# The spectral branch in pieces between the convolution units, the half convolutions behind them, the upsampling in quarters

## The chip, the cores and the metric

One core of a Trainium2 chip runs the whole program. The metric is the device time in microseconds, the median of several executions. TensorE (PE) multiplies; VectorE (DVE), ScalarE (ACT) and GpSimd (POOL) do the element-wise work; SyncE (SP) issues the DMAs.

## What is computed

Two layers on x of (4, 256, 64, 64) in fp32. Layer 0 is full self-attention over the 4096 pixels of an image plus a residual. Layer 1 splits the 256 channels; x1 is the lower half, x2 the upper:

```python
q_l = conv2d(x1, wq, bq, pad=1) * BNS
k_l = conv2d(x1, wk, bk, pad=1) * BNS
v_l = conv2d(x1, wv, bv, pad=1) * BNS
q_h = spectral_transform(x2, w_st1, w_stfu, w_st2) * BNS
k_h = conv2d(x2, wk2, bk2, stride=2, pad=1) * BNS
v_h = conv2d(x2, wv2, bv2, stride=2, pad=1) * BNS
attn_h = channel_attn(q_h, k_h, v_h, temperature)
attn_l = channel_attn(q_l, k_l, v_l, temperature)
attn_h = upsample2x_align(attn_h)
return conv2d(jnp.concatenate([attn_h, attn_l], axis=1), w_out, b_out)
```

The spectral transform is: mean over 2x2, 1x1 convolution, relu, a real 2-D Fourier transform of 32x32, a 1x1 convolution with relu that mixes real and imaginary parts, the inverse transform, the sum with its own input, and a last 1x1 convolution.

## The kernel before, in words

The four images run one after another. An image has these stages:

1. **Projection and attention** (some 530 us): q, k and v, then eight groups of 512 queries. The change touches only when GpSimd transforms the rows for the next stage beside the last groups.
2. **Units** (98 us). The three 3x3 convolutions of x1 are made by a row transform. GpSimd (`transform`) turns the rows of a window into six transformed planes, in a high and a low fp32r half. There are four windows of 16 rows and three units for each: queries and keys of half the window, values, queries and keys of the other half. A unit is three parts (`unit_part`) into the three PSUM banks of `SETS[u % 2]`, each part two products of 9 matmuls ("three": high times high, high times low, low times high). VectorE's `head` combines the parts into the output rows; for query-key units its `tail`, with ScalarE's `tail_squares` and `tail_unit`, normalizes the keys and splits keys and queries, and TensorE's `low_gram` adds the unit to the channel-attention gram two units later.
3. **Spectral branch and half convolutions** (L516 on in TensorE's program): the spectral branch is a chain of ten steps on TensorE; each is copied or split by ScalarE (and VectorE's `sp_split` for the low half) into `ring`, `stage` or `resid`, and is followed by the next. Between the steps stand pieces of the stride-2 convolutions `v_conv` and `k_conv` into banks 7 and 6. Step 1 waits `d_in`, the DMA of the transform matrices and the stride-2 weights from DRAM (`load_d`, `d_store`).
4. **End**: VectorE adds the inverse transform to its input and splits it (L1255, `sp_z`), TensorE makes the last 1x1 convolution, the gram of the half-resolution branch is taken, and `chain(b, 1, ...)` on VectorE and ScalarE makes the softmax with which the output weights are folded (`fold_weights`, L502; `f_lo`). VectorE's `up_step` upsamples the whole of v in nine steps, the first eight of them between the spectral splits; GpSimd makes the odd rows (L1471, L1474) and an addition of the even ones (L1477). ScalarE copies `up_hi` (L888) and VectorE subtracts `up_lo` in four quarters. The output is made in four chunks of 1024 pixels, four banks each; ScalarE evacuates them (L898, `r_out`) and SyncE stores them and reloads the image buffer for the next image.

The order of each engine is written out by hand, one in-order stream for each, joined by counting semaphores: `sp_ps` (a spectral result lies in PSUM), `sp_hi`, `sp_lo` (its high and low half are in SBUF), `sp_f` (a plain copy is), `t_h`, `t_l` (split keys and queries), `head_d` (steps of `head`), `cv_ps`, `cv_out` (half convolution done, evacuated), `up_d`, `up_rest`, `up_h`, `up_l` (upsampling by VectorE, by GpSimd, its high and low halves), `r_ps`, `r_out` (output chunk in PSUM, evacuated). An instruction that waits holds all that is behind it on its engine.

L311 to L313 are the three matmuls of `three`, L317 a transpose, L905 VectorE's low half (`sub`), L351 the first projection of an image.

Of the kernel before, what the change touches and what calls it, by code (L numbers as in the profile page):

```python
# [74 lines left out]
HEAD = 7  # L75
COPY_NO = [sum(1 if x[0] == "qk" else 2 for x in UNITS[:u]) for u in range(NUNIT + 1)]
# [14 lines left out]
def build(nc, x, weights, weights2, consts, brow, d_store, out):  # L91
    ctx = ExitStack()
    with ctx:
# [53 lines left out]
        H2, L2 = (z[:, D0:D0 + 8 * GW].rearrange("p (t c) -> p t c", c=GW) for z in (vhi, vlo))  # L147
        fold = {0: (qmax[:, 0:C], qmax[:, C:2 * C]),
                1: (vhi[:, D0 + 8 * GW:D0 + 8 * GW + C], vlo[:, D0 + 8 * GW:D0 + 8 * GW + C])}
# [4 lines left out]
        t_win = [[qk[:, w * T_WIN + a * T_ONE:w * T_WIN + (a + 1) * T_ONE].rearrange("p (m h z) -> p m h z", m=6, h=2)  # L154
                  for a in range(2)] for w in range(2)]
        H1, L1 = (qk[:, 2 * T_WIN + a * 4 * GW:2 * T_WIN + (a + 1) * 4 * GW].rearrange("p (t c) -> p t c", c=GW) for a in range(2))
# [12 lines left out]
        OUT_BANKS = (0, 1, 4, 7)  # L169
# [28 lines left out]
        UP_STEPS = 9  # L198
# [12 lines left out]
        d_x = up_room[:, 0:HH * K].rearrange("p (y x) -> p y x", x=K)  # L211
        d_y = up_room[:, 0:K * W].rearrange("p (y x) -> p y x", x=W)
        row = lambda w_: w_.unsqueeze(1).to_broadcast([P, HH, K])
        col = lambda w_: w_.unsqueeze(2).to_broadcast([P, K, W])
# [12 lines left out]
        def freq(dst):  # L227

            d, s = [], []
            for bank, k0, n in ((0, 0, 8), (1, 8, 8), (2, 16, 1)):  # L230
                v = ps[:, bank, 0:n * 64].rearrange("p (k r y) -> p k r y", r=2, y=HH)
                for r in range(2):
                    d.append(dst[64 * r:64 * (r + 1), k0 * 32:(k0 + n) * 32].rearrange("p (k y) -> p k y", y=HH))
                    s.append(v[64 * r:64 * (r + 1), :, r, :])
            return d, s

        def ky_tiles(dst):

            return ([dst[:, 0:512], dst[:, 512:1024], dst[0:32, 1024:1280]],
                    [ps[:, 2, :], ps[:, 3, :], ps[0:32, 4, 0:256]])  # L240
# [3 lines left out]
        def _(sp):  # L244
# [63 lines left out]
        def _(pe):  # L308
# [147 lines left out]
            def unit_part(b, u, part):  # L456

                kind, w, i = UNITS[u]
                bank = SETS[u % 2][part]
                t_h_, t_l_ = t_win[w % 2]  # L460
                for half, m in enumerate(((1, 3), (2, 4), (0, 5))[part]):
                    if kind == "qk":
                        o = ps[:, bank, half * GW:(half + 1) * GW]
                        if m == 1:
                            pe.matmul(o, sel[0:64, :], bias_qk[0:64, :], start=True, stop=False)
                        for dx in range(3):
                            x_h, x_l = (z[:, m, i, 2 * dx:2 * dx + P] for z in (t_h_, t_l_))
                            c = slice(W_L + m * U_P + dx * TAP, W_L + m * U_P + dx * TAP + GW)
                            last = three(o, x_h, x_l, whi[:, c], wlo[:, c], dx == 0 and m != 1, dx == 2)
                    else:  # L470
                        o = ps[:, bank, half * GW:(half + 1) * GW].rearrange("p (h z) -> p h z", h=2)
                        for dx in range(3):
                            x_h, x_l = (z[:, m, :, 2 * dx:2 * dx + P] for z in (t_h_, t_l_))
                            c = slice(W_L + m * U_P + dx * TAP + GW, W_L + m * U_P + dx * TAP + GW + P)
                            last = three(o, whi[:, c], wlo[:, c], x_h, x_l, dx == 0, dx == 2)
                last.then_inc(u_ps, 1)
# [10 lines left out]
            def gram(hi, lo, n, first, last):  # L487

                for i in range(n):
                    m = three(ps[:, 5, 0:GW], hi[:, i, P:GW], lo[:, i, P:GW], hi[:, i, :], lo[:, i, :],  # L490
                              first and i == 0, last and i == n - 1)
                return m

            def low_gram(b, n):

                pe.wait_ge(t_l, b * 20 + 2 * n + 2)
                gram(H1, L1, 4, n == 0, n == 7).then_inc(g_ps, 1)
# [14 lines left out]
            with pe.Fori(0, B) as b:  # L512

                for s in range(2):
                    pe.wait_ge(r_out, b * 16 + (1 if s == 0 else 3))
                    project(b, 0, s, True)  # L516
# [22 lines left out]
                for u in range(NUNIT):  # L539
                    unit_begin(b, u)  # L540
                    unit_part(b, u, 0)
                    if u >= 2 and UNITS[u - 2][0] == "qk":
                        low_gram(b, QK_NO[u - 2])
                    unit_part(b, u, 1)
                    unit_part(b, u, 2)

                lo0 = b * 7
                nine = lambda k: slice(k, k + P)
                pe.wait_ge(pool_lo, b + 1)
                pe.wait_ge(d_in, b * 32 + 32)  # L550
# [1011 lines left out]
```

## Time and profile before

| | us |
|---|---|
| median of 3 runs | 3020.07 (3018.13 to 3020.53) |
| the profiled execution | 3023.51 |
| its span | 3021.6 |
| TensorE busy | 2878.2 (95%) |
| VectorE busy | 2116.4 (70%) |
| ScalarE busy | 1545.7 (51%) |
| GpSimd busy | 615.8 (20%) |

The mean granted clock of TensorE is 0.978. The chain that ended last is TensorE for 82% of the span and VectorE for 9%. A row of the profile names line, engine, operation and tiles. Busy times of TensorE are modelled at their ends and overlap by up to the pipeline's depth, so the distance from start to start is the cost of a matmul in a row of them.

### The profile page before, as it was taken

How to read it: one execution, taken by the hardware profiler on the slowest of the kernel's cores; microseconds unless marked ns; L12 is line 12 of the kernel's file. 1: busy time of each engine (PE TensorE's matmuls, PEld its weight loads, DVE VectorE, ACT ScalarE, POOL GpSimd, SP SyncE). 2: the span in 40 equal slices, each digit the busy share in tenths (PEclk: the TensorE clock that was granted, in tenths of full speed). 3: DMA queues.
4: the chain of work that ended last, by engine and by line, in shares of the span. 5: the costliest groups of instructions: out<-in, count | busy, mean ns of one | idle time of the engine just before them, and what ended most of it. 6: DMA issues, size and time to landing. Idle time of an engine off the chain costs nothing.

```text
span 3021.6 us, 58616 instructions
## 1 busy us (share of the span) xinstructions
PE 2878.2 (95%) x20372; PEld 2678.2 (89%) x20372; DVE 2116.4 (70%) x3439; ACT 1545.7 (51%) x2762; POOL 615.8 (20%) x742
## 2 busy tenths in 40 slices
PE   6999999998899999999889999999988999999997
PEld 5899999996799999999779999999967999999996
DVE  5677777686667777768667777767766777776775
ACT  4555555524555555552455555554245555555434
POOL 2344001451200000145120000024412000002531
PEclk9999999999999999999899999999989999999998
DMA  2200000100300000010020000001011000000101
GB/s 74 78 12 8 0 0 0 54 1 1 112 1 0 0 0 0 0 54 1 19 94 1 0 0 0 0 0 54 1 54 60 1 0 0 0 0 0 54 2 56
DMA packets 22771, 59.92 MB, mean 20 GB/s; under 512 B 1890, under 2 KB 4196, under 8 KB 21348
## 3 DMA queue, kind: packets, MB, share of 16 engines
q1 hardware_dynamic: 22628, 58.14, 5.4%
q8 instruction: 74, 1.21, 0.2%
q14 instruction: 69, 0.57, 0.1%
HBM read 37.36 MB, written 20.77 MB: 19 GB/s over the span
## 4 chain that ended last, share of the span: by engine, by line
PE 82%; DVE 9%; issue 5%; ACT 2%; DMA 1%; DVEq 0%; ACTq 0%; SPq 0%
PE ps L399 16%; PE ps L401 16%; PE ps L400 16%; PE ps L323 8%; PE ps L330 7%; PE ps L311 6%; PE ps L312 5%; PE ps L313 5%; DVE vlo L905 1%; DVE ring L905 1%; DVE mx L935 1%; PE ps L441 1%; DVE qk L905 1%; PE ps L336 1%; DVE image L1042 1%
## 5 line engine op out<-in xcount | busy, mean ns | idle before, releaser
L905 DVE TENSOR_TENSOR ring<-ps,ring 128x512 fp32r<-128x512 f32 (+1 forms) x1076 | 737.6, 686 | 641.2 <-ACT ps L766 568.0
L399 PE MATMUL ps<-vhi,ring 128*128 128x258 f32 x4096 | 1161.4, 284 | 0.8
L401 PE MATMUL ps<-vhi,ring 128*128 128x258 f32 x4096 | 1157.6, 283 | 0.0
L400 PE MATMUL ps<-vlo,ring 128*128 128x256 f32 x4096 | 1153.5, 282 | 0.0
L765 ACT ACTIVATE ring<-ps 128x512 fp32r<-128x512 f32 x1024 | 612.4, 598 | 846.0 <-PE ps L323 846.0
L400 PEld LDWEIGHTS ps<-vlo,ring 128*128 128x128 f32 x4096 | 776.5, 190 | 44.8
L399 PEld LDWEIGHTS ps<-vhi,ring 128*128 128x128 f32 x4096 | 777.4, 190 | 36.4 <-DVE stage L1003 6.5
L401 PEld LDWEIGHTS ps<-vhi,ring 128*128 128x128 f32 x4096 | 777.0, 190 | 0.0
L766 ACT ACTIVATE ps<-ps 128x512 f32<-128x512 f32 x1024 | 608.1, 594 | 0.0
L929 DVE TENSOR_REDUCE mx<-ps 128x1 f32<-128x512 f32 x896 | 591.3, 681 | 1.8 <-PE ps L330 1.7
L323 PE MATMUL ps<-qk 128*128 (+1 forms) x1024 | 414.1, 405 | 8.6 <-DVE ring L905 6.2
L330 PE MATMUL ps<-qk,qmax 96*128 96x512 f32 x896 | 318.7, 396 | 0.0
L1289 POOL CAST qmax<-qk 96x512 fp32r (+1 forms) x28 | 17.1, 611 | 1383.7 <-PE ps L385 1357.4
L323 PEld LDWEIGHTS ps<-qk 128*128 128x128 f32 x1024 | 195.5, 191 | 22.9 <-DVE ring L905 9.1
L311 PE MATMUL ps<-whi,qk 128*128 128x256 f32 x576 | 167.3, 290 | 0.0
L312 PE MATMUL ps<-wlo,qk 128*128 128x256 f32 x576 | 163.8, 284 | 0.0
L313 PE MATMUL ps<-whi,qk 128*128 128x256 f32 x576 | 163.4, 284 | 0.0
L330 PEld LDWEIGHTS ps<-qk,qmax 96*128 96x128 f32 x896 | 154.2, 189 | 0.0
L718 ACT ACTIVATE image<-image 128x512 f32<-128x512 f32 x32 | 20.2, 633 | 191.5 <-DVE image L1045 191.5
L311 PEld LDWEIGHTS ps<-whi,qk 128*128 128x128 f32 x576 | 110.8, 192 | 4.1
L312 PEld LDWEIGHTS ps<-wlo,qk 128*128 128x128 f32 x576 | 110.7, 192 | 0.0
L313 PEld LDWEIGHTS ps<-whi,qk 128*128 128x128 f32 x576 | 110.6, 192 | 0.0
(230 smaller groups left out, 4132.2 us busy)
## 6 DMA issues: line engine op xcount, KB each, us to landing
image<-x SPq DMA_DIRECT2D x32, 512.0 KB, 5.2
out<-stage SPq DMA_DIRECT2D x64, 256.0 KB, 4.4
vhi<-d_store SPq DMA_DIRECT2D x4, 1952.0 KB, 8.8
vlo<-d_store SPq DMA_DIRECT2D x4, 1952.0 KB, 13.1
stage<-weights SPq DMA_DIRECT2D x4, 488.0 KB, 3.4
d_store<-whi SPq DMA_DIRECT2D x1, 1952.0 KB, 6.1
d_store<-wlo SPq DMA_DIRECT2D x1, 1952.0 KB, 12.3
stage<-weights SPq DMA_DIRECT2D x6, 288.0 KB, 3.0
```

What stands on the lines that cost most here:

```text
L311: pe.matmul(o, w_hi_ap, x_hi_ap, start=start, stop=False)
L312: pe.matmul(o, w_hi_ap, x_lo_ap, start=False, stop=False)
L313: return pe.matmul(o, w_lo_ap, x_hi_ap, start=False, stop=stop)
L323: pe.matmul(ps[:, 4 + t % 2, :], k_st[:, t * P:(t + 1) * P], q_st[:, bass.ds(group * CHUNK, CHUNK)], start=True, stop=True).then_inc(s_rea ...
L330: pe.matmul(ps[:, 6 + i % 2, :], qmax[0:96, qt * P:(qt + 1) * P], k_st[0:96, jc * CHUNK:(jc + 1) * CHUNK], start=True, stop=True).then_inc ...
L399: pe.matmul(ps[:, qt, 0:VC], hi, vhi_t[:, t, :], start=(t == 0), stop=False)
L400: pe.matmul(ps[:, qt, 0:C], hi, vlo_t[:, t, :], start=False, stop=False)
L401: last = pe.matmul(ps[:, qt, 0:VC], lo, vhi_t[:, t, :], start=False, stop=(t == NT - 1))
L765: act.activation(prob[:, t % 4, 0, :], ps[:, 4 + t % 2, :], ACT.Exp)
L766: act.activation(ps[:, 4 + t % 2, :], ps[:, 4 + t % 2, :], ACT.Exp).then_inc(p_full, 1)
L905: return dve.tensor_tensor(o, a, f(b_), ALU.subtract)
L929: dve.tensor_reduce(mx_t[:, i // NCH, i % NCH:i % NCH + 1], ps[:, 6 + i % 2, :], AX.X, ALU.max).then_inc(m_free, 1)
```

## The change

**TensorE.** `unit_part` is cut into halves. Spectral work is renumbered into 24 pieces that fit one PSUM bank (7); two stand in each of units 1 to 11, after half 1 and after half 4. Each piece waits for what ScalarE or VectorE make of the piece before it. Pieces 23 and 24 (the last transform, banks 2 and 7) and the half convolutions, keys first, stand behind the units. The second v convolution stands behind the gram of the half-resolution branch. Output banks are 0, 1, 6 and 4.

**ScalarE and VectorE** handle piece by piece, in `spectral` and `spectral_lo`, between the steps of `head` and `tail`. `tail` now normalizes the keys before it splits the queries, and the split of the keys is a step of its own (`tail_unit`) behind the odd piece's split.

**Upsampling.** VectorE makes each quarter whole (`up_quarter`, ten counts each) with its low split behind it; GpSimd only makes the odd rows of each quarter. ScalarE's copies of quarters 2 and 3 stand in the output loop, ahead of the evacuations of chunks 0 and 1.

**GpSimd** transforms window 0 one group earlier, and window 1 in the last attention group; the layout of `qk` and of `H2`, `L2` is moved for that. **SyncE** waits for the low splits before it reloads a chunk of the image.

```diff
+SP_UNIT = 1
+FLOAT = (1, 2, 5, 6, 12, 13, 14, 18, 19, 20)
+SPLIT = (3, 4, 7, 8, 9, 10, 11, 15, 16, 17, 21, 22)
...
-        OUT_BANKS = (0, 1, 4, 7)
+        OUT_BANKS = (0, 1, 6, 4)
+        SP_BANK = 7
...
-                with sp.Fori(0, NCH // 2) as c2:
+                for c2 in range(NCH // 2):
                     store(b, c2)
+                    sp.wait_ge(up_l, b * 4 + min(2 * c2 + 2, 4))
+                    apart(sp)
                     load(b + 1, c2)
...
+            def spectral(b, k):
+
+                if k > 1:
+                    if k - 1 in FLOAT:
+                        pe.wait_ge(sp_f, b * NF + F_NO(k - 1))
+                    elif k - 1 in SPLIT:
+                        pe.wait_ge(sp_lo, b * NS + S_NO(k - 1))
...
+                    if k == 1:
+                        pe.wait_ge(pool_lo, b + 1)
+                        pe.wait_ge(d_in, b * 32 + 32)
...
                 for u in range(NUNIT):
                     unit_begin(b, u)
...
+                    for j in range(6):
+                        unit_half(b, u, j)
+                        if j == 1 and u >= 2 and UNITS[u - 2][0] == "qk":
+                            low_gram(b, QK_NO[u - 2])
+                        if j in (1, 4) and u >= SP_UNIT:
+                            spectral(b, 2 * (u - SP_UNIT) + (1 if j == 1 else 2))
...
+                half_conv(ps[:, 0, :], 0, 0, range(0, 4))
...
+                spectral(b, 23)
+                half_conv(ps[:, 0, :], 0, 0, range(4, 9)).then_inc(cv_ps, 1)
+                low_gram(b, QK_NO[NUNIT - 1])
+                spectral(b, 24)
+                half_conv(ps[:, 1, :], 0, 1, range(0, 3))
+                pe.wait_ge(cv_out, b * 4 + 1)
+                transposes(ps[:, 0, :], kbuf[0], QT).then_inc(t_ps, 1)
+                half_conv(ps[:, 1, :], 0, 1, range(3, 9)).then_inc(cv_ps, 1)
...
+                half_conv(ps[:, 2, :], 9 * P, 0, range(9)).then_inc(cv_ps, 1)
+                for h in range(HCH):
+                    pe.wait_ge(t_l, b * 20 + 18 + 2 * h)
+                    last = gram(H2[h], L2[h], h == 0, h == 1)
+                last.then_inc(g_ps, 1)
+                half_conv(ps[:, 7, :], 9 * P, 1, range(9)).then_inc(cv_ps, 1)
...
+                evac(v_h[:, 0:CHUNK], 2, bscaled[:, 4:5], b * 4 + 3)
                 chain(b, 1, 0)
                 act.activation(stat[:, 7:8], ident[:, 0:1], ACT.Exp)
...
+                evac(v_h[:, CHUNK:2 * CHUNK], 7, bscaled[:, 4:5], b * 4 + 4)
...
+                chain(b, 1, 1)
+                up_high(0)
+                chain(b, 1, 2)
+                up_high(1)
+                for c2 in range(NCH // 2):
+                    if c2 < 2:
+                        up_high(c2 + 2)
                     for s in range(4):
                         act.wait_ge(r_ps, b * 16 + c2 * 4 + (s + 1))
...
+                up_quarter(b, 0)
                 for step in range(4):
                     chain(b, 1, step)
...
+                up_lo_quarter(b, 0)
+                chain(b, 1, 4)
+                for q in range(1, 4):
+                    up_quarter(b, q)
+                    up_lo_quarter(b, q)
...
+                for w in range(2):
+                    for h in range(2):
+                        after = ((6 * NT, 7 * NT), (7 * NT + 14, 7 * NT + 26))[w][h]
+                        pool.wait_ge(s_ready, b * (NCH * NT) + after)
+                        apart(pool)
+                        zero_edges(w, h)
+                        transform(b, w, h, stage[:, 1088:1088 + T_SC] if w == 0 else image[:, 0:T_SC])
```

## Rows read from the trace of the kernel before

**Rows 1.** Busy time in stretches: stretch, length, engines, PEclk, DMA share, GB/s

```profile
core 0: us, PE busy (x) PEld busy (x) DVE busy (x) ACT busy (x) POOL busy (x), PEclk, DMA share, GB/s
1327.73:1426.03 98.30, 93.27 (x741) 90.68 (x741) 84.74 (x136) 25.58 (x46) 73.14 (x93) 0.98 0.10 40
1426.03:1523.10 97.07, 84.43 (x435) 69.38 (x433) 53.88 (x78) 45.50 (x77) 14.38 (x5) 0.91 0.17 60
1347.78:1351.80 4.02, 4.02 (x21) 4.02 (x22) 3.90 (x8) 0.60 (x1) 3.84 (x7) 0.58 0.01 2
1484.01:1491.60 7.59, 7.59 (x30) 7.11 (x31) 6.45 (x13) 2.58 (x6) 0.00 (x0) 0.50 0.00 0
```

**Rows 2.** Waits of TensorE, 1320 to 1540: us in total, times, longest

```profile
PE ps L311 <- DVE ring L905: 6.5, 2, 5.9
PE ps L311 <- DVE qk L905: 5.0, 3, 4.0
PE ps L502 <- DVE attn L1133: 4.3, 1, 4.3
```

**Rows 3.** Time line of TensorE: start, duration, line, operation, tiles

```profile
1336.70 0.28 PE L311 MATMUL ps<-qk,whi 128*128 128x256 f32 x1
...
1434.51 0.41 PE L311 MATMUL ps<-vhi 128*128 128x512 f32 x1
...
1437.59 0.22 PE L311 MATMUL ps<-vhi,ring 128*128 128x128 f32 x1
...
1440.21 0.48 PE L311 MATMUL ps<-vhi 128*128 128x512 f32 x1
...
1506.36 0.39 PE L311 MATMUL ps<-qk,qmax 128*128 x1
...
1522.85 0.40 PE L313 MATMUL ps<-vhi,vlo 128*128 x1
```

**Rows 4.** TensorE's instructions on tile ring, and then on tile stage, by stretch

```profile
1426.00:1472.00 46.00, 13.05 (x99) 1.00 0.00 1
...
1426.00:1472.00 46.00, 4.48 (x34) 1.00 0.00 1
```

**Rows 5.** SyncE's time line at 1326, and the DMA issues with us to landing

```profile
1326.62 0.42 SPq L264 DMA_DIRECT2D vlo<-d_store  x1
...
vlo<-d_store SPq DMA_DIRECT2D x1, 1952.0 KB, 13.2
```

**Rows 6.** Time line of VectorE in the units, no GpSimd beside it from 1406.3

```profile
1406.47 0.68 DVE L1045 TENSOR_TENSOR image<-ps,image 128x512 f32<-128x512 f32 x1
...
1411.65 0.69 DVE L1032 TENSOR_TENSOR image<-ps,image 128x512 f32<-128x512 f32 x1
...
1413.85 0.42 DVE L1042 SCALAR_TENSOR_TENSOR image<-image 128x256 f32<-128x256 f32 x1
```

**Rows 7.** Time line of all engines at 1379

```profile
1379.01 2.17 POOL L1409 TENSOR_TENSOR qk<-image,qk 128x768 fp32r<-128x768 f32 x1 [0.18 <-POOL qk L1406]
...
1379.35 2.11 DVE L1041 SCALAR_TENSOR_TENSOR image<-image 128x256 f32<-128x256 f32 x1
```

**Rows 8.** Time lines of VectorE and GpSimd at the upsampling

```profile
1457.26 1.18 DVE L1147 TENSOR_TENSOR image<-image 128x992 f32<-128x992 f32 x1
...
1473.19 5.67 DVE L1161 TENSOR_TENSOR image<-image,cst 128x1984 f32<-128x1984 f32 x1
...
1468.67 3.52 POOL L1471 TENSOR_TENSOR image<-image,cst 128x1984 f32<-128x1984 f32 x1 [62.40 <-DVE qk L905]
1472.37 4.41 POOL L1474 TENSOR_TENSOR image<-image 128x1984 f32<-128x1984 f32 x1 [0.18 <-POOL image L1471]
```

**Rows 9.** Time lines of ScalarE and VectorE at the first outputs

```profile
1496.37 1.28 ACT L884 ACT_TABLE_LOAD   x1
...
1497.78 1.04 ACT L888 ACTIVATE vhi<-image 128x1024 fp32r<-128x1024 f32 x1
...
1503.74 0.69 ACT L898 ACTIVATE stage<-ps,cst 128x512 f32<-128x512 f32 x1 [0.44 <-PE ps L313]
...
1501.79 2.35 DVE L905 TENSOR_TENSOR vlo<-image,vhi 128x1024 fp32r<-128x1024 f32 x2
```

More of the change, by code:

```diff
@@ L454, in half_conv, with unit_half @@
                 return last
-            def unit_part(b, u, part):
+            def unit_half(b, u, j):
                 kind, w, i = UNITS[u]
-                bank = SETS[u % 2][part]
+                part, half = j // 2, j % 2
+                m = ((1, 3), (2, 4), (0, 5))[part][half]
+                o = ps[:, SETS[u % 2][part], half * GW:(half + 1) * GW]
                 t_h_, t_l_ = t_win[w % 2]
[L461 to L476, printed above, removed]
@@ new lines, in unit_half @@
+                if kind == "qk":
+                    if m == 1:
+                        pe.matmul(o, sel[0:64, :], bias_qk[0:64, :], start=True, stop=False)
+                    for dx in range(3):
+                        x_h, x_l = (z[:, m, i, 2 * dx:2 * dx + P] for z in (t_h_, t_l_))
+                        c = slice(W_L + m * U_P + dx * TAP, W_L + m * U_P + dx * TAP + GW)
+                        last = three(o, x_h, x_l, whi[:, c], wlo[:, c], dx == 0 and m != 1, dx == 2)
+                else:
+                    o = o.rearrange("p (h z) -> p h z", h=2)
+                    for dx in range(3):
+                        x_h, x_l = (z[:, m, :, 2 * dx:2 * dx + P] for z in (t_h_, t_l_))
+                        c = slice(W_L + m * U_P + dx * TAP + GW, W_L + m * U_P + dx * TAP + GW + P)
+                        last = three(o, whi[:, c], wlo[:, c], x_h, x_l, dx == 0, dx == 2)
@@ L485, in unit_begin, with gram @@
                     pe.wait_ge(m_free, b * M_PER_IMAGE + M_PER_IMAGE + 2)
-            def gram(hi, lo, n, first, last):
-                for i in range(n):
+            def gram(hi, lo, first, last):
+                for i in range(4):
                     m = three(ps[:, 5, 0:GW], hi[:, i, P:GW], lo[:, i, P:GW], hi[:, i, :], lo[:, i, :],
-                              first and i == 0, last and i == n - 1)
+                              first and i == 0, last and i == 3)
                 return m
@@ L595, in _ @@
-                last.then_inc(sp_ps, 1)
-                k_conv(0, range(4, 6))
-                pe.wait_ge(sp_f, b * 4 + 3)
-                for part in range(2):
-                    transposes(ps[:, 2 + part, :], stage[:, part * 544:part * 544 + 512], 4)
-                for part in range(2):
-                    last = pe.transpose(ps[0:32, 4, part * P:(part + 1) * P], stage[:, part * 544 + 512:part * 544 + 544], ident)
-                last.then_inc(sp_ps, 1)
-                k_conv(0, range(6, 9)).then_inc(cv_ps, 1)
@@ L621, in _ @@
[L621 to L630 removed]
+                pe.wait_ge(head_d, b * (HEAD * NUNIT) + HEAD * (NUNIT - 1))
@@ L640, in _ @@
                 pe.wait_ge(vl_l, b * 4 + 4)
[L641 to L650 removed]
+                for s in range(4):
                     output(0, s, True)
[L652 to L655 removed]
                 fold_weights(b, 1)
```

517 lines of the change are left out of this document (245 added, 272 removed).

## The prediction

> **What bounds the kernel now.** I read the waits of TensorE over the second image first, then its busy time and clock by stage, then the time lines of all engines from the last attention group to the next image. In attention TensorE does not wait; all that this change can touch lies between an image's first convolution unit (1327.7 us in the second image) and its last output matmul (1523.1), 195.4 us, four times. In the first 98.3 us, the twelve units, TensorE is busy 93.3; in the 97.1 us behind them only 84.4, with a mean clock of 0.91 [rows 1]. The waits name four holes: 5.9 us for VectorE's split of z, 4.3 us for the softmax before the second folding of the output weights, 5.0 us in the units for the split of a unit's key rows (4.0 us of it at the third unit, 4.2 between starts) [rows 2]; two holes of 0.7 to 0.9 us come with them. Each long hole also costs clock: after the 4.2 us the granted clock was 0.58 for 4.0 us (1.7 us lost), after the 5.9 us it was 0.50, that is 1.2 GHz, for 7.6 us (3.8 lost) [rows 1]; behind the 4.3 us I take 2.4, between the two. So an image holds about 18 us of idle time and 8 us of lost clock. The work itself is unchanged: matmuls follow each other at 0.11 us for 128 columns and 0.26 us for 512 ([rows 3]: 24 from 1437.59 to 1440.21, 12 from 1434.51 to 1437.59).
>
> **Unit stage after the change.** It begins as 98.3 - 5.2 (the waits) - 1.7 (clock) = 91.4 us. Added are spectral pieces 1 to 22: in the trace these matmuls are busy 13.1 + 4.5 us [rows 4]; by start times, without the overlap at the ends of groups, 15.8, and 16.3 since the second mixing (four of 272 columns times three) becomes six matmuls of 512 and six of 32. New is a wait: piece 1 stands in unit 1 behind its first part, which ends at 1336.8 [rows 3], and needs the transform weights, whose second load is issued at 1326.6 and lands 13.2 us later, at 1339.8 [rows 5]. That is 3.1 us of idle where before the load was needed 86 us later; behind TensorE stand pieces and units, so nothing hides it. I add 1.4 us of clock for it, less than the 1.7 behind 4.2 us. In return the 4.2 us at the third unit goes: VectorE gets 3 us more and no longer shares the stretch with the window-1 transforms of GpSimd, which now lie in the last attention group; next late there is nothing, by my schedule t_l comes at 1345 and TensorE at 1348. Those transforms (and window 0's, a group earlier) I cost at nothing: there TensorE's own work covers them, as VectorE's splits run two tiles ahead of it; without that cover one blocked 2.1 us instruction [rows 7] per transform would show, at most 4 us an image.
>
> VectorE in the rest of the stage: a unit without GpSimd beside it costs it 4.5 us of tail and 3.2 of head (1407.15 to 1411.65 to 1414.87 [rows 6]), TensorE about 6.6 plus 1.4 of gram (54 and 12 matmuls of 0.12: by the stage, 91.4 us over twelve units and seven grams). Twelve of the 22 pieces now add a split of 0.7 us; TensorE gets 0.75 us per piece, so VectorE keeps its distance on average. The tail's new order hides the wait for the key copy behind the query split. A piece waits for its predecessor through ScalarE and VectorE: 0.1 + 0.7 + 0.7 us against 3.3 us of unit matmuls between two pieces, but the odd piece's split is queued on VectorE behind the whole of tail(u-1), and tail_unit(u-1) and head(u) are queued behind it; where two query-key units follow each other (units 6 and 9) my schedule has VectorE 0.4 to 0.6 us late. I take 1.0 us an image (bounds 0 and 6). Unit stage: 91.4 + 16.3 + 3.1 + 1.4 + 1.0 = 113.2 us.
>
> **End stage after the change.** Count from the last unit's end. A half convolution is 27 matmuls, 6.9 us; a gram 1.4 and piece 23 or 24 1.3 (12 matmuls each); four transposes 0.4, a fold 0.6, a quarter output 0.7. In order TensorE has: K conv 0 with piece 23 inside (8.2), gram and piece 24 (11.0), K conv 1 with a transpose inside (18.3), fold 0, the last 1x1 convolution with a transpose (22.4), V conv 0 (29.3), gram (32.1), V conv 1 (39.0), the low half of output chunk 0 (41.8), fold 1 (42.4). The other engines against it: the gram is there at 9.7, but VectorE first adds and splits z in turns with ScalarE until 13.1 (piece 24 at 11.0, then 0.7 three times); scaling, mask and maximum take 2.2 us, the squares of keys 0.6; on ScalarE stand root, table load (1.28 [rows 9]) and exp until 18.1; fold 0's softmax is ready at 18.6, 0.3 us late. The keys of half 1 are transposed at 21.0; square, table load, root, value copy, key and query copy on ScalarE (0.6, 1.3, 0.3, 1.1, 0.6, 0.6, and VectorE's parts between) put their split at 27.3 against 29.3. V conv 0 is evacuated at 30.1, the first quarter goes to 36, the second gram's chain to 38; its exp stands on ScalarE behind the evacuation of V conv 1 (39.8), and the softmax comes at 40.9 against 41.8. So the 5.9 and the 4.3 us and their clock (16.4 us) really go. After fold 1 the copy and split of the folded weights (0.4 each) put the high half of chunk 0 at F = 43.4; it ends at 46.2.
>
> **Then the new hole.** The upsampled quarters are now made one after another in VectorE's order: quarter q, its low split, quarter q + 1. And ScalarE's order is high copy 1, high copy 2, then the four evacuations of chunk 0. TensorE's chunk 1 uses the same four banks, so it waits for evacuations that are queued behind high copy 2. Cost of a quarter, D: on 248 and 512 elements VectorE's instructions cost 0.42 and 0.68 [rows 6] (whole ones 1.18 for 992 [rows 8]); with the order of their waits the horizontal half takes 2.0 us and the vertical difference 0.7, together 2.7. Then VectorE has two instructions of 0.7 and GpSimd two of about 1.1 and 1.3 (3.52 and 4.41 for the whole [rows 8], a quarter of each and about 0.2). They do not run side by side: a VectorE instruction of 0.42 took 2.11 while GpSimd's lay over it [rows 7], and the whole vertical product took 5.67 instead of 2.2 [rows 8]. One after another they make 3.7, so D = 6.4 (bounds 5.3 and 8). A high copy is 1.04, a low split 1.2, an evacuation 0.69 [rows 9], 0.06 each for the hand-over. First evacuation: F + 2D + 1.1 + 1.2 + 1.1 + 0.8 = F + 17.0 = 60.4. TensorE is idle from 46.2 to 60.4, 14.2 us. Chunk 1 takes 5.6 us (72 matmuls from 1506.36 to 1522.85, 0.23 each [rows 3]) and about 2.7 of lost clock: 68.7. Chunk 2 waits for the evacuation of chunk 1 behind high copy 3: F + 3D + 6.5 = 69.1 (a third quarter, copy, split and evacuation). Two chunks more, 11.2, and 0.2 for stores: 80.5 us.
>
> The Trainium skill (SBUF - State Buffer, Who interferes with whom) says that the port pair of VectorE and GpSimd is locked for a whole instruction and the loser blocks. By that D is 6.4; if the two shared it and slowed little, D would be 5.3 and the time that of the first rival. The trace agrees with the lock. It also says (VectorE: DVE Perf Modes, The TRN2 errata) that each instruction from SBUF pays a fixed extra latency, which speaks against quarters: four times the 0.42 us of a quarter is 1.7 us against 1.18 for the whole.
>
> **Sum.** 113.2 + 80.5 = 193.7 us against 195.4: 1.7 us an image, 7 us in all. The profiled execution took 3023.5 us (span 3021.6), 3.4 above the median of 3020.1; its sum is 3016.5, and the median's 3013. SyncE's added wait for the low splits before each reload holds its later stores too, but the last quarter is split at 68.3 and the first reload is needed at 82, the others later; cost nothing, and if that cover failed, one load of 5 us. The hole at the image switch stays.
>
> **Rivals.**
> First, *the quarters are cheap*: GpSimd and VectorE overlap, D = 5.3. For it: VectorE could win both turns and GpSimd's 2.6 us run behind its first product. Against it: the 2.11 and the 5.67 us. Then evacuations start at F + 14.8, chunk 1 ends at 66.6, the end stage is 78.0: another 2.5 an image, 3003 us.
> Second, the slower one, *the upsampling becomes the bound*: from D = 7.5 on, F + 3D + 6.5 rules the end, and each us of D costs 3 an image. The place is the chain from one quarter to the next across four engines; every hand-over counted at 0.06 could be 0.2. At D = 8 the end stage is 85.3, 3.1 us an image more than before: 3032 us. For it: ten dependent instructions a quarter; against it: most waits are on instructions two back.
> Third, *the spectral pieces come late in the units*: VectorE is busy 84.7 of 98.3 us there [rows 1] and GpSimd 73. If the bound of 6 us holds instead of 1, that is 5 us an image, 3033 us. For it: two tight places in my schedule; against it: only 5.0 us of waits for VectorE there today, 4.2 of them at one place.
> Fourth, *nothing moves*: the tail's gain equals the new hole, 3020 us.
>
> **Chances.** Forecast 3013 (3006 to 3020): 0.38. Quarters cheap: 0.22. Upsampling slower: 0.17. Pieces late: 0.14. Nothing moves: 0.09. A measurement of this kernel can tell about 0.2%, 6 us. Of the forecast 0.23 lies below 3014 and 0.15 within; of the late pieces 0.03 is within, of the last case 0.06 within and 0.03 above. Faster 0.45, same 0.24, slower 0.31. The range 2996 to 3040 leaves out 0.1 at either side: the low end is D = 5.3 with no unit waits and no clock loss (3003 - 7), the high end the second or third rival with part of the other.
>
> **What would show it.** In the units, TensorE waiting 3 us for the DMA of the weights at the second unit, the 4.2 us gone, 22 pieces between units, the stage near 113 us. Behind them no hole of over 1 us until the first outputs, and full clock. Then one idle stretch of about 14 us before chunk 1, ended by ScalarE's evacuation, clock 0.5 after it, and four VectorE quarters 8.8 us apart. Wrong would be: evacuations that do not wait for high copy 2, a quarter far from 6.4 us, waits for the spectral split in most units, or TensorE waits in the last attention group.

## The result, and the profile after

| | before | after |
|---|---|---|
| median, us | 3019.1 (3016.51 to 3020.53, 4 runs) | 2990.36 (2988.45 to 2991.93, 4 runs) |
| ratio, 95% interval | | 0.9908 (0.9896 to 0.992) |
| the profiled execution | 3023.51 | 2988.98 |
| its span | 3021.6 | 2986.9 |

The kernel is 28.7 us faster, 7.2 us per image. I had predicted 3013, 1.7 us per image, and the result lies 5.6 us below the low end of my range, 2996. Of the page of the changed kernel, these are the lines of busy time and of the chain that ended last:

```profile
PE 2850.5 (95%) x20372; PEld 2659.3 (89%) x20372; DVE 2085.7 (70%) x3563; ACT 1548.9 (52%) x2770; POOL 587.1 (20%) x770
...
PE 87%; DVE 3%; issue 3%; DMA 3%; ACT 1%; POOL 1%; DVEq 0%; SPq 0%; ACTq 0%; POOLq 0%
```

TensorE carries out the same 20372 matmuls in 28 us less of busy time, at a mean clock of 0.983 against 0.978. The two profiled executions lie 34.5 us apart, since that of before was 4.4 above its median and that of the changed kernel 1.4 below. The stages of an image that the change touches account for 31 of them: 188.1, 188.1, 189.5 and 189.6 us in the four images against 199.1, 195.4, 195.8 and 195.7, all read at the edges of [rows 1]. VectorE's share of the chain falls from 9% to 3%. The second image by stretches, with the columns of [rows 1]: the units, the end stage, the four us behind the wait for the weights, the idle stretch before output chunk 1, and the stretch behind it.

```profile
1314.91:1424.94 110.03, 107.69 (x875) 104.79 (x875) 82.56 (x151) 39.10 (x72) 45.70 (x58) 1.00 0.09 36
1424.94:1503.00 78.06, 64.43 (x302) 51.32 (x300) 49.26 (x93) 32.48 (x52) 13.42 (x10) 0.91 0.22 73
1326.86:1330.86 4.00, 4.00 (x32) 3.82 (x31) 2.98 (x7) 3.10 (x6) 0.00 (x0) 1.00 0.01 2
1471.00:1483.62 12.62, 0.01 (x1) 0.01 (x1) 7.94 (x13) 2.84 (x4) 5.38 (x4) 0.68 0.00 1
1483.62:1489.30 5.68, 5.68 (x13) 4.45 (x14) 4.74 (x11) 1.58 (x3) 2.42 (x2) 0.50 0.81 254
```

The waits of TensorE from 1310 to 1530, to be set beside [rows 2]:

```profile
PE ps L332 <- ACT stage L929: 12.7, 1, 12.7
PE ps L332 <- DVE vlo L936: 4.0, 4, 2.0
PE ps L332 <- DMA vlo<-d_store: 2.3, 1, 2.3
PE ps L372 <- ACT stage L929: 0.8, 1, 0.8
```

The 5.9 us for z, the 4.3 us for the softmax and the 4.0 us at the third unit are gone. Of the 4.0 us for `vlo`, 1.97 stand in the next image's projection. The time line of TensorE has these holes in the two stages: the second weight load, the start of output chunk 0's high half (0.93 us, as before the change), and chunk 1.

```profile
1326.36 0.50 PE L332 MATMUL ps<-ring,vhi 128*128 128x512 f32 x1 [2.34 <-DMA vlo<-d_store]
...
1467.89 0.50 PE L332 MATMUL ps<-vhi 128*128 128x512 f32 x1 [0.93 <-DVE vlo L936]
...
1483.62 0.79 PE L332 MATMUL ps<-qk,qmax 128*128 x1 [12.65 <-ACT stage L929]
```

Behind the wait for the weights the clock was not the same in every image. The waits are 2.59, 2.34, 2.66 and 2.79 us; in the first two images the four us behind them are at 1.00, in the last two at 0.66 and 0.65:

```profile
2064.85:2068.85 4.00, 4.00 (x20) 3.87 (x21) 2.98 (x6) 3.27 (x6) 0.00 (x0) 0.66 0.00 2
2805.64:2809.64 4.00, 4.00 (x20) 3.86 (x21) 2.98 (x7) 3.15 (x6) 0.00 (x0) 0.65 0.01 2
```

So from the matmul behind this wait to chunk 1 the last two images take 158.8 us, the first two 157.3 (2064.85 to 2223.60, 1326.36 to 1483.62).

How the 12.65 us come about is read from three engines. First ScalarE: high copy 1, high copy 2, and only then the four evacuations, merged into one row.

```profile
1473.65 1.06 ACT L917 ACTIVATE vhi<-image 128x1024 fp32r<-128x1024 f32 x1 [6.27 <-POOL image L1514]
1481.84 1.06 ACT L917 ACTIVATE vhi<-image 128x1024 fp32r<-128x1024 f32 x1 [7.13 <-POOL image L1514]
1482.80 2.40 ACT L929 ACTIVATE stage<-ps,cst 128x512 f32<-128x512 f32 x4
```

VectorE, the beginning of a quarter, its vertical instructions, its low split, and the beginning of the next quarter:

```profile
1467.76 0.41 DVE L1188 TENSOR_TENSOR image<-image 128x248 f32<-128x248 f32 x1
...
1469.63 0.69 DVE L1200 TENSOR_TENSOR image<-image 128x512 f32<-128x512 f32 x1
1470.36 0.69 DVE L1208 TENSOR_TENSOR image<-image,cst 128x512 f32<-128x512 f32 x1
1471.09 1.41 DVE L1210 TENSOR_TENSOR image<-image 128x512 f32<-128x512 f32 x1
1474.74 1.23 DVE L936 TENSOR_TENSOR vlo<-image,vhi 128x1024 fp32r<-128x1024 f32 x1 [2.24 <-ACT vhi L917]
1475.88 0.41 DVE L1188 TENSOR_TENSOR image<-image 128x248 f32<-128x248 f32 x1
```

GpSimd, the odd rows of that quarter:

```profile
1470.51 1.45 POOL L1511 TENSOR_TENSOR image<-image,cst 128x512 f32<-128x512 f32 x1 [9.38 <-DVE image L1200]
1472.13 1.49 POOL L1514 TENSOR_TENSOR image<-image 128x512 f32<-128x512 f32 x1 [0.18 <-POOL image L1511]
```

A quarter goes from 1467.76 to 1473.62 (L1514's end): D = 5.86 us. VectorE's second vertical instruction takes 1.41 instead of 0.69 beside GpSimd, and then VectorE stands idle for 2.24 us, because the low split of the quarter is next in its order and waits for ScalarE's copy. The quarters follow each other at 8.1 us (1467.76 to 1475.88).

### The profile page after: what moved, and what is told of

It is laid out like the page before. It is cut to its first block, busy times and chain, and to the rows that moved or that the text cites. A ratio compares the mean times of both kernels' runs of the same rounds, so it can differ in the third digit from the quotient of the medians.

```text
span 2986.9 us, 59057 instructions
## 1 busy us (share of the span) xinstructions
PE 2850.5 (95%) x20372; PEld 2659.3 (89%) x20372; DVE 2085.7 (70%) x3563; ACT 1548.9 (52%) x2770; POOL 587.1 (20%) x770
## 4 chain that ended last, share of the span: by engine, by line
PE 87%; DVE 3%; issue 3%; DMA 3%; ACT 1%; POOL 1%; DVEq 0%; SPq 0%; ACTq 0%; POOLq 0%
PE ps L420 17%; PE ps L422 16%; PE ps L421 16%; PE ps L344 8%; PE ps L351 7%; PE ps L332 7%; PE ps L334 6%; PE ps L333 6%; DMA vlo<-d_store 2%; DMA image<-x 1%; DVE mx L966 1%; PE ps L462 1%; DVE vlo L936 1%; POOL image L1514 1%; PE ps L338 1%
## 5 line engine op out<-in xcount | busy, mean ns | idle before, releaser
L936 DVE TENSOR_TENSOR ring<-ps,ring 128x512 fp32r<-128x512 f32 x1084 | 739.7, 682 | 626.0 <-ACT ps L788 567.4
L344 PEld LDWEIGHTS ps<-qk 128*128 128x128 f32 x1024 | 195.4, 191 | 22.8 <-DVE ring L936 9.1
L332 PE MATMUL ps<-vhi 128*128 128x512 f32 (+2 forms) x240 | 97.1, 405 | 3.7 <-DVE vlo L936 3.7
```

Of the source, the lines that this page charges most:

```text
L332: pe.matmul(o, w_hi_ap, x_hi_ap, start=start, stop=False)
L344: pe.matmul(ps[:, 4 + t % 2, :], k_st[:, t * P:(t + 1) * P], q_st[:, bass.ds(group * CHUNK, CHUNK)], start=True, stop=True).then_inc(s_rea ...
L936: return dve.tensor_tensor(o, a, f(b_), ALU.subtract)
```

## The experiments

Theory: the changed kernel loses time where three orders meet, VectorE's (quarter, low split, next quarter), ScalarE's (high copies ahead of evacuations) and the early first piece of the spectral branch (the DMA), and it gains from holes that leave the units and the end. Rivals are that the upsampling as such is the bound, that a queue behind these takes over, and that parts of the change bring the gain without the rest. All ratios are to the kernel before, with 95% intervals. The tables of waits are of TensorE, over some 240 us that hold the second image's units and outputs.

### The order of ScalarE

```diff
                 for c2 in range(NCH // 2):
-                    if c2 < 2:
-                        up_high(c2 + 2)
                     for s in range(4):
...
+                    if c2 < 2:
+                        up_high(c2 + 2)
```

> The changed kernel with one thing moved: on ScalarE the high copies of quarters 2 and 3 stand behind the evacuations of output chunks 0 and 1 instead of ahead of them. Theory A (the 12.7 us hole before chunk 1 is an order of ScalarE laid over the chain of quarters): TensorE starts chunk 1 as soon as quarter 1 is split, one quarter (5.9 us) and its copy earlier, about 8.2 us behind the start of the high half of chunk 0 instead of 15.7; after that it waits once more for quarter 3 (some 2 us), and an image gains about 5 us: 2970 us. Rival B (VectorE's chain of quarters bounds the end whatever ScalarE does): the wait only moves to chunks 2 and 3, gain below 1.5 us an image: 2985 to 2990 us.

Measured: 2981.95 us, ratio 0.9876 (0.9855 to 0.9897), some 2 us per image below the changed kernel's 0.9908, nearer to theory B in time. The time line of TensorE:

```profile
1476.97 0.79 PE L332 MATMUL ps<-qk,qmax 128*128 x1 [5.30 <-DVE vlo L936]
...
1492.90 0.49 PE L332 MATMUL ps<-qk,qmax 128*128 x1 [1.75 <-DVE vlo L936]
...
1501.26 0.49 PE L372 MATMUL ps<-ring,whi 128*128 128x512 f32 x1 [2.52 <-ACT stage L927]
...
1511.84 0.58 PE L332 MATMUL ps<-whi,ring 128*128 128x256 f32 x1 [4.67 <-DVE vlo L936]
```

The hole before chunk 1 falls from 12.65 to 5.30 us, so the evacuations behind high copy 2 had made 7.35 us of it, as theory A says. But most of this comes back: 1.75 us at chunk 3, which now waits for its quarter, 2.52 instead of 0.80 at the image switch, and 4.67 instead of 1.97 in the next image's projection, with the clock at 0.50 over the four us behind it (0.67 in the changed kernel).

### The order of VectorE

`up_quarter` is cut into `up_x` (the horizontal half) and `up_y` (the rest); the horizontal half of the next quarter fills VectorE's wait for ScalarE's copy.

```diff
+                up_x(b, 1)
                 for q in range(1, 4):
-                    up_quarter(b, q)
+                    up_y(b, q)
+                    if q < 3:
+                        up_x(b, q + 1)
                     up_lo_quarter(b, q)
```

> The changed kernel with VectorE's order alone changed: the horizontal half of quarter q + 1 (2.0 us) stands ahead of the low split of quarter q, where VectorE waited 2.2 us for GpSimd and ScalarE. Theory A: with ScalarE's order as it is, the first evacuation comes 1.9 us earlier, and an image gains 1.5 to 2.5 us: 2980 to 2984 us. Rival B (the quarters' length is the bound): three idle times of 2.2 us go, 4 to 6 us an image: 2966 to 2974 us.

Measured: 2979.57 us, ratio 0.9869 (0.9848 to 0.9891), theory A's time. The hole is 11.3 us. It shrinks by 1.4 us only, since the evacuations still stand behind high copy 2, but every later quarter comes earlier, and chunks 2 and 3 with it.

### Both orders

> Both of the orders together. Theory A: TensorE waits only for the low split of quarter 1 (8.3 us behind the start of chunk 0's high half, 5.5 us of idle) and then runs through; an image gains about 7 us, 2960 us, more than the two alone would add up to. Rival B (the stores of the output, 6 us a chunk, are next late): the gain is that of ScalarE's order alone, 2970 us.

Measured: 2967.98 us, ratio 0.9834 (0.9812 to 0.9856): rival B's time, but not its ground, as ScalarE's order alone gave 2982. The two gains add: 0.0032 and 0.0039 alone, 0.0074 together, and neither grows beside the other as theory A has it. TensorE, then SyncE behind the first outputs:

```profile
1473.54 0.79 PE L332 MATMUL ps<-qk,qmax 128*128 x1 [5.80 <-DVE vlo L936]
...
1495.24 0.54 PE L372 MATMUL ps<-ring,whi 128*128 128x512 f32 x1 [2.48 <-ACT stage L927]
```

```profile
1479.04 3.80 SPq L289 DMA_DIRECT2D out<-stage  x4
1486.11 1.02 SPq L274 DMA_DIRECT2D image<-x  x2
1487.38 3.01 SPq L289 DMA_DIRECT2D out<-stage  x4
```

The last 2.48 us come from SyncE, the queue that rival B named. SyncE holds the reload of chunk 1 until the quarters are split (1486.11) and has the stores of chunk 2 behind it, and ScalarE's next evacuation waits 5.57 us for a store to land before it may write `stage`:

```profile
1493.48 0.69 ACT L927 ACTIVATE stage<-ps,cst 128x512 f32<-128x512 f32 x1 [5.57 <-DMA out<-stage]
```

The chain was there before; in the changed kernel the same wait is shorter:

```profile
1501.85 2.64 ACT L929 ACTIVATE stage<-ps,cst 128x512 f32<-128x512 f32 x4 [3.52 <-DMA out<-stage]
```

### The first piece later

Piece 1 moves from behind half 1 of its first unit to behind half 4, piece 2 to behind half 5.

```diff
-                        if j in (1, 4) and u >= SP_UNIT:
-                            spectral(b, 2 * (u - SP_UNIT) + (1 if j == 1 else 2))
+                        first, second = (4, 5) if u == SP_UNIT else (1, 4)
+                        if j in (first, second) and u >= SP_UNIT:
+                            spectral(b, 2 * (u - SP_UNIT) + (1 if j == first else 2))
```

> The changed kernel with pieces 1 and 2 of the second unit placed after its halves 4 and 5 instead of 1 and 4, past the landing of the weights. Theory: the 2.3 to 2.8 us wait for that DMA goes and nothing takes its place, 2.5 us an image: 2980 us. Rival: ScalarE's key copy is queued behind piece 1, so VectorE's key split and the next unit's head come 3 us later and TensorE waits at the third unit for them: 2986 to 2990 us.

Measured: 2977.72 us, ratio 0.9864 (0.9843 to 0.9884). No row for the DMA is left in the waits:

```profile
PE ps L332 <- ACT stage L930: 12.7, 1, 12.7
PE ps L332 <- DVE vlo L937: 4.0, 6, 1.2
PE ps L372 <- ACT stage L930: 1.8, 1, 1.8
...
PE ps L332 <- ACT stage L828: 0.3, 1, 0.3
```

That is 13 us for four waits of 2.3 to 2.8 us (10.4 together) and the half clock behind two of them (1.5 us each): the wait for the load is real and nothing covered it.

### The pieces side by side

To see what the distance between two pieces is worth, the second piece of each unit stands one half behind the first instead of three.

```diff
-                        if j in (1, 4) and u >= SP_UNIT:
+                        if j in (1, 2) and u >= SP_UNIT:
```

> The changed kernel with the two spectral pieces of a unit one half (1.1 us) apart instead of three (3.3 us). It prices the prediction's third rival. Theory: a hand-over TensorE, ScalarE, VectorE, TensorE takes 1.5 us or more, and where the odd piece's split is queued behind the tail of a query-key unit 2 to 3 us; so TensorE waits at most of the eleven second pieces, 0.5 to 2.5 us each, together 8 to 15 us an image: 3022 to 3050 us. Rival: the hand-overs are shorter than the rows let think and the distance does not matter: under 2 us an image, 2998 us.

Measured: 3046.82 us, ratio 1.0091 (1.0074 to 1.0108), 14 us per image above the changed kernel. Waits of TensorE (the profiled execution is the longest of the four, 3053.79):

```profile
PE ps L332 <- ACT stage L929: 12.7, 1, 12.7
PE ps L332 <- DVE ring L936: 4.7, 3, 2.3
PE ps L338 <- DVE ring L936: 3.7, 4, 2.7
```

The waits for `ring`, VectorE's splits between pieces, are in no row of the changed kernel's second image. With two short ones for `stage` they make 9.4 us of idle time; the mean clock from the first unit to 1460 is 0.95. So the rival of late pieces describes a real mechanism; in the changed kernel the distance of three halves keeps it at zero.

### The second gram late

The half-resolution gram stands behind V conv 1 and the low halves of output chunk 0, directly ahead of fold 1.

```diff
                 half_conv(ps[:, 2, :], 9 * P, 0, range(9)).then_inc(cv_ps, 1)
-                for h in range(HCH):
-                    pe.wait_ge(t_l, b * 20 + 18 + 2 * h)
-                    last = gram(H2[h], L2[h], h == 0, h == 1)
-                last.then_inc(g_ps, 1)
                 half_conv(ps[:, 7, :], 9 * P, 1, range(9)).then_inc(cv_ps, 1)
...
+                for h in range(HCH):
+                    pe.wait_ge(t_l, b * 20 + 18 + 2 * h)
+                    last = gram(H2[h], L2[h], h == 0, h == 1)
+                last.then_inc(g_ps, 1)
                 fold_weights(b, 1)
```

> The changed kernel with one move: the second gram (half resolution) stands behind the convolution of V's second half and the low halves of output chunk 0, directly ahead of the second folded weights. The prediction costed its softmax chain at nothing because those pieces cover it. Theory A (the cover is what hides it): TensorE waits about 4.3 us for the second folded weights, the length of the same wait in the kernel before, and 1 to 2 us of clock go with it, so 5.5 to 6 us per image, 3012 to 3015 us. Theory B (the chain sets nothing: VectorE's quarters and chunk 1's wait absorb it, since TensorE stands 12.7 us there anyway): the hole at chunk 1 shrinks by what the new one takes, total within 4 us of the changed kernel, 2986 to 2994 us.

Measured: 3010.12 us (3004.63 to 3012.74, 6 runs), ratio 0.9965 (0.9953 to 0.9978), 4 to 5 us per image above the changed kernel, 2 us in all under what theory A gives and far from B. TensorE, and the stretches behind fold 1 with their clock:

```profile
1478.11 1.22 PE L584 MATMUL ps<-cst,attn 128*128 128x256 f32 x2 [3.93 <-DVE attn L1169]
1480.26 0.80 PE L332 MATMUL ps<-vhi 128*128 128x512 f32 x1 [0.93 <-DVE vlo L936]
1495.99 0.79 PE L332 MATMUL ps<-qk,qmax 128*128 x1 [10.24 <-ACT stage L929]
```

```profile
1478.11:1480.11 2.00, 1.22 (x2) 0.50 (x2) 1.56 (x2) 0.75 (x2) 0.00 (x0) 0.50 0.00 0
1480.26:1484.26 4.00, 4.00 (x9) 3.14 (x10) 3.90 (x9) 0.00 (x0) 1.39 (x1) 0.50 0.00 0
```

The softmax's hole is back with 3.93 us. It is not paid out of the later one, as theory B would have it: chunk 1 still begins 15.73 us after the high half of chunk 0 (1480.26 to 1495.99; 1467.89 to 1483.62 before this edit). The wait before it shrinks to 10.24 us only because TensorE spends the difference at half clock.

### Two small edits of the kernel before

Which part of the change carries the gain? First, in the kernel before, only the earlier transforms of windows 0 and 1, with the layout of `qk` that they need and VectorE's wait for window 1 (both not shown):

```diff
+                for w in range(2):
+                    for h in range(2):
+                        after = ((6 * NT, 7 * NT), (7 * NT + 14, 7 * NT + 26))[w][h]
+                        pool.wait_ge(s_ready, b * (NCH * NT) + after)
+                        apart(pool)
+                        zero_edges(w, h)
+                        transform(b, w, h, stage[:, 1088:1088 + T_SC] if w == 0 else image[:, 0:T_SC])
```

> The kernel before with GpSimd's transforms moved alone: window 0 a group earlier, window 1 into the last attention group (with the layout that this needs). Theory A: the 4.0 us wait at the third unit is VectorE's first queue (pads, pooled split, head, tail), stretched some 3 us by GpSimd beside it; without that 0.7 us of wait are left and no clock is lost: 5 us an image, 3000 us. Rival B: the queue itself is too long and the wait stays above 2 us: 2 us an image or less, 3011 us. Beside attention neither sees a wait.

Measured: 2995.91 us, ratio 0.9927 (0.991 to 0.9943). At the third unit TensorE waits 0.49 us where it waited 4.0:

```profile
1330.22 0.39 PE L314 MATMUL ps<-qk 128*128 128x256 f32 x1 [0.49 <-DVE qk L908]
```

This alone is 5.5 us per image (0.0073 of 3020, by four) of the change's 7, a little more than theory A had. All the rest, spectral pieces between units, half convolutions behind them and quarters, adds 1.4 us per image; by the two intervals it could be anything from nothing to 3 us.

Second, in the kernel before, only step 7 of the upsampling, moved from ahead of the wait for z to behind the key and query splits:

```diff
-                up_step(b, 7)
                 dve.wait_ge(sp_ps, b * 10 + 10)
...
-                for i in range(8, UP_STEPS):
+                for i in range(7, UP_STEPS):
```

> The kernel before with one instruction of VectorE moved: the vertical product of the whole upsampling (L1161, 5.67 us beside GpSimd) stands behind the splits of the half-resolution keys and queries instead of ahead of the addition of z. Theory A: the 5.9 us hole and its 3.8 us of half clock are made by this instruction standing in line; without it the hole is at most 1 us, and VectorE has 3.6 idle us later for it. 8 us an image, 32 in all: 2988 us, as much as the whole change gives. Rival B: GpSimd's addition and the evacuations are next late and the upsampling's end moves back by what is saved: less than 3 us an image, 3008 us or more.

Measured: 3004.73 us, ratio 0.996 (0.9946 to 0.9974). VectorE's L1161, then TensorE:

```profile
1475.60 2.21 DVE L1161 TENSOR_TENSOR image<-image,cst 128x1984 f32<-128x1984 f32 x1
```

```profile
1473.93 0.50 PE L311 MATMUL ps<-qk,qmax 128*128 128x512 f32 x1 [2.56 <-DVE vlo L905]
...
1475.73 0.38 PE L311 MATMUL ps<-vhi 128*128 128x256 f32 x1 [0.83 <-DVE vlo L1097]
```

The vertical product that took 5.67 us beside GpSimd [rows 8] takes 2.21 alone, and the 5.9 us for z are 0.7; but the key and query splits are next late, with 2.56 and 0.83 us and a clock of 0.57 over the four us behind the second, and the softmax's 4.3 us stay. Of a hole of 5.9 us with 3.8 of clock only 3 us per image are gained, nearer to theory B.

Both together:

> The two small edits of the kernel before, together: the transforms made early and upsampling step 7 moved behind the wait for the key and query sums. Alone they gave 24 us (3020 to 2996) and, in their session, 12 to 15 us (to 3005). Theory A (the waits that they take away lie in different stages, so the gains add): 2996 - 12 = 2984 us, 2980 to 2988, below the changed kernel's 2990 without any of its interleaving. Theory B (the late key and query splits that step 7 left behind it, 2.56 and 0.83 us, are what both gains share, so they overlap): 2994 to 2998. The trace should show the waits of 5.9 and of 4.0 us both below 1 us.

Measured: 2979.24 us (2976.88 to 2981.18), ratio 0.9866 (0.985 to 0.9882). The gains add (0.0073 and 0.0040 alone, 0.0134 together, a little over the sum, but the intervals of the three allow equality), nearer to theory A's time. So two short edits of the kernel before beat the whole change.

### SyncE's order, and the best version

SyncE issues the stores of chunks 1 and 2 ahead of the reload of chunk 1 instead of holding them behind it.

```diff
-                for c2 in range(NCH // 2):
-                    store(b, c2)
-                    sp.wait_ge(up_l, b * 4 + min(2 * c2 + 2, 4))
-                    apart(sp)
-                    load(b + 1, c2)
+                store(b, 0)
+                sp.wait_ge(up_l, b * 4 + 2)
+                apart(sp)
+                load(b + 1, 0)
+                store(b, 1)
+                store(b, 2)
+                sp.wait_ge(up_l, b * 4 + 4)
+                apart(sp)
+                load(b + 1, 1)
+                store(b, 3)
+                load(b + 1, 2)
+                load(b + 1, 3)
```

> The changed kernel with SyncE's order alone changed: it issues the stores of chunks 1 and 2 ahead of the reload of chunk 1, where it stood waiting for the upsampling's quarters with those stores behind it. The prediction costed this queue at nothing. Theory A (in the changed kernel the wait it causes on ScalarE mostly ends while TensorE stands for the late upsampling): 0 to 1.5 us per image, 2984 to 2991 us, the hole of 12.7 us unchanged. Theory B (the reloads' queue also delays the next image's start, whose wait of 0.8 us and half clock are its doing): 2 to 3 us per image, 2978 to 2983 us.

Measured: 2986.08 us (2983.51 to 2986.38), ratio 0.9889 (0.9872 to 0.9905); the hole before chunk 1 is the same 12.65 us. That is one us per image, theory A's time, and the interval overlaps that of the changed kernel, so my cost of nothing was nearly right there.

Both orders of upsampling and evacuation with the late first piece, SyncE as in the changed kernel (what was expected of it was written when the run behind it, at 2944.5 us, was known):

> Both orders of the upsampling and of the evacuations, and the first piece of the spectral branch late, with SyncE's order as in the changed kernel: the version at 2944.5 us less its SyncE edit. Theory A (gains add: both orders gave 2968.0, the late piece 12.6 us on the changed kernel): 2955.4 us, 2952 to 2959, so that SyncE's order is worth 11 us once the hole is short, against nearly nothing on the changed kernel. Theory B (the late piece is worth more once the hole is short and SyncE's order nothing): 2944 to 2948 us.

Measured: 2956.37 us (2953.79 to 2957.66), ratio 0.9792 (0.9776 to 0.9808), as theory A has it: the late piece adds its 12 us to both orders.

And the same with SyncE's order:

> The changed kernel with both orders, the late piece 1, and SyncE's stores of chunks 1 and 2 ahead of the reload of chunk 1, which waits for the last low split. Theory: with both orders the image switch waits 2.5 us for evacuations, which wait 5.6 us for a store that SyncE issues 3 us late behind the reload's wait; with the stores first this and its half clock go, and the three other gains add up: 2968 - 12 (piece 1) - 12 = 2944 us. Rival: the reloads come later now and the next projection waits for them: 2956 us or more.

Measured: 2944.46 us, ratio 0.9759 (0.9743 to 0.9775), the time that the theory gave. That is 46 us below the changed kernel and 35 below the two small edits. Waits of TensorE:

```profile
PE ps L339 <- DVE vlo L944: 9.3, 8, 5.8
```

Left are 5.8 us before chunk 1, the time of a quarter. The image switch, first with SyncE's old order and then with its new one:

```profile
1488.92 0.79 PE L372 MATMUL ps<-ring,whi 128*128 128x512 f32 x1 [2.70 <-ACT stage L928]
```

```profile
1485.10 0.49 PE L379 MATMUL ps<-ring,whi 128*128 128x512 f32 x1 [1.01 <-ACT stage L935]
```

The same SyncE edit is worth 4 us by the medians while the long hole stands (2990.4 to 2986.1) and 12 when it is short (2956.4 to 2944.5). By the ratios it is 6 and 10 us, and the intervals alone do not set the two apart. The switches do: with the long hole the three of them wait 4.0 us in all with the old order and 2.2 with the new, with the short hole 8.2 and 1.7, and there the four us behind each have a clock of 0.57 to 0.65 with the old order and 1.00 with the new. So a queue that seemed free was covered by TensorE's idle time.

## Why the prediction was wrong

In the second image the stages are 110.0 and 78.1 us where I had 113.2 and 80.5. That is 5.6 us too much. Each forecast event took place at its place; the sizes of six terms were off, all toward the slow side. The list goes by the second image. It is one of the two short ones: over the four, the stages have a mean of 188.8 us where I had 193.7, 20 us together. The two profiled executions lie 27.5 us further apart than my 7 (the medians 22 to 23), so some 8 us of these are in no term of mine: the first image of the kernel before took 199.1 us where I took 195.4 for each, and some 4 us lie outside these stages, at the image switch among others (1.71 us of idle time before the change, 0.80 behind it).

- **Wait for the weights: 3.1, measured 2.34** (2.34 to 2.79 in the four images). I took the one landing of 13.2 us of [rows 5]; the DMA issue of the changed kernel shows 12.5 in the second image, and its load was issued at 1313.80. I gave the landing time no bounds.

```profile
vlo<-d_store SPq DMA_DIRECT2D x1, 1952.0 KB, 12.5
```

- **Clock behind it: 1.4, measured 0 in the first two images and 1.5 in the last two.** I had scaled from the clock behind 4.2 us of idle time as if the loss were in proportion; behind waits of nearly the same length it came in two images and not in the other two, and my figure is near the one that came.
- **Hand-over of the pieces: 1.0, measured 0.** The waits show no row for it. My two tight places, 0.4 to 0.6 us late, were not there.
- **The way to F: 43.4, measured 42.95** (1424.94 to 1467.89). All covers held: fold 0 and the gram do not wait, fold 1 begins at 1466.37, and with the late gram the same chain costs its 3.93 us.
- **A quarter, D: 6.4, measured 5.86.** This is the largest term: it counts twice on the way to chunk 1, which began at F + 15.7 and not F + 17.0 (0.2 of these 1.3 us are hand-overs). Up to the vertical product a quarter took 2.6 us (1467.76 to 1470.36; I had 2.7), and from there to L1514's end 3.26 (I had 3.7). That VectorE and GpSimd take turns was right (1.41 us for an instruction of 0.69). As I read the rows, GpSimd's own shares are a quarter of 3.52 and of 4.41 (0.9 and 1.1), and the 0.2 us that I put on each lie inside VectorE's turns; no run measured GpSimd's instruction alone on a quarter.
- **Behind chunk 1's start: 20.1, measured 19.4**, with half clock for 5.7 us (2.8 lost, I had 2.7). The remaining 0.7 us are output chunks that did not wait for their quarters as long as I had them; the quarters follow each other at 8.1 us where I had 8.8.

Summed: 0.8 + 1.4 + 1.0 = 3.2 us in the units and 0.4 + 1.3 + 0.7 = 2.4 behind them, 5.6 us in this image.

**The range** failed on its own. Its low end was the first rival (3003) less 7 us for no unit waits and no clock loss; these two terms are 2.4 us an image, so 9.6, and the DMA's 3.1 had no lower bound at all. With 9.6 and the measured 0.8 times four the low end is 2990. The rival's end stage of 78.0 us came out (78.1), but by luck: D was 5.86 and not 5.3, so the two engines don't overlap as it said, and other terms made up the rest.

**What I had right**: the two long holes and their clock that leave the end stage (16.4 us), the third unit's wait (5.5 us per image by the run with the transforms alone; I had 5.9), and the hole before chunk 1, 14.2 forecast and 12.65 measured, with its cause, which the runs with the two orders show. The transforms in the last attention group are free, as I had costed them: TensorE has no wait of 0.3 us or more there. That it never waits in attention, as I wrote, holds for the last groups only; the kernel before has some 7 us of waits between 780 and 1320, and the change leaves them. SyncE's wait, costed at nothing, is about 1 us per image.

**What I hadn't weighed** is that the parts are nearly independent. The sum shows it, if read that way: the transforms give 5.9, and all else together costs 4.2 by my terms, where it gained 1.4. In the second image the large move takes 18.7 us out of the end stage, 12.6 of idle time (three holes of 0.7 to 0.9 beside the two long ones; I had counted two) and 6.1 of clock, and puts as much back: 13.6 of idle time and 2.8 of clock there, and 2.34 in the units.

The Trainium skill (SBUF - State Buffer, Who interferes with whom) says that the port pair of VectorE and GpSimd is an exclusive lock. The rows agree as far as VectorE is the one that waits: its instruction takes 1.41 us instead of 0.69 and, over the whole image, 5.67 instead of 2.21. GpSimd's instruction beside the latter took the same 4.41 us when VectorE's stood elsewhere. The Trainium skill (VectorE: DVE Perf Modes, The TRN2 errata) has a fixed latency that each instruction from SBUF pays, and here too the trace agrees: four quarters of 0.41 us are 1.64 where the whole instruction took 1.18.

## What to carry to other kernels

Before a large interleaving, cost each of its parts as an edit by itself: here the move of one engine's transforms carried some three quarters of the gain, and with a second edit of two lines beside it beat the whole change. Where a producer is cut into pieces, the consumer that frees buffers must stand ahead of the next piece on its engine, and work without an input from the other engine fills the wait between pieces. And a wait costed at nothing because another idle stretch covers it has to be costed again as soon as that stretch gets shorter.

## What was not expected of the hardware

- The length of TensorE's idle time does not settle what clock follows. In the changed kernel the granted clock was 1.00 over the four us behind 2.34 and 2.59 us, 0.66 and 0.65 behind 2.66 and 2.79; with the gram late it was 1.00 behind 2.88 us of the second image, 0.50 behind 2.98 of the third and 0.50 behind the softmax's 3.93. Behind the 12.65 us it was 0.50 for 5.7 us in the second image and 0.74 over the same length in the third. So waits of nearly the same length differ by 1.5 us or more in what they cost.
- A store that is issued late holds more than itself: ScalarE stood 5.57 us for the landing of one, with TensorE's next image behind it.
